# Reordering the first block of a scan kernel: weight copies, evacuations and transposes

**Profile.** How to read it: one execution, slowest core, us unless ns; L and a number is a source line. 1 busy time by engine, 2 the same in 40 slices (tenths; PEclk the granted TensorE clock), 3 DMA queues, 4 the chain that set the end, 5 groups by cost and what they waited for, 6 DMA issues and landing times. The chain is left out here.

```text
span 370.8 us, 5982 instructions; the slowest of 8 cores (365.6 to 370.8 us)
## 1 busy us (share of the span) xinstructions
PE 326.7 (88%) x2136; PEld 261.5 (71%) x2136; DVE 254.5 (69%) x465; ACT 192.3 (52%) x363; POOL 119.1 (32%) x171
## 2 busy tenths in 40 slices
PE   1558799999999999999999988964977899999994
PEld 1448677777777867778988864442753899999993
DVE  2468986889979986799598538987627265444424
ACT  2465275457654286336642487532636575556631
POOL 4356432301231122303122414312013266555530
PEclk9959899999999999999899999998899899999999
DMA  6993302032000057000800134000898457552201
GB/s 176 300 313 111 114 5 27 0 114 57 1 2 0 0 145 196 0 3 0 110 6 0 24 93 150 8 3 3 216 325 311 141 170 230 174 190 63 58 0 57
DMA packets 21157, 36.11 MB, mean 97 GB/s; under 512 B 4488, under 2 KB 6280, under 8 KB 20616
## 3 DMA queue, kind: packets, MB, share of 16 engines
q1 hardware_dynamic: 19016, 34.42, 30.2%
q0 software_dynamic: 2112, 1.31, 2.8%
HBM read 32.12 MB, written 4.92 MB: 100 GB/s over the span
## 5 line engine op out<-in xcount | busy, mean ns | idle before, releaser
L1032 PE MATMUL pj<-xt_hi,w_hi 128*128 128x512 f32 (+4 forms) x208 | 82.8, 398 | 11.0 <-ACT dt_heads L643 6.6
L1034 PE MATMUL pj<-xt_hi,w_lo 128*128 128x512 f32 (+4 forms) x208 | 74.2, 357 | 0.0
L1033 PE MATMUL pj<-xt_lo,w_hi 128*128 128x512 f32 (+4 forms) x208 | 74.0, 356 | 0.0
L605 ACT ACTIVATE raw<-pj 128x512 f32<-128x512 f32 (+1 forms) x46 | 23.4, 509 | 67.6 <-PE pj L1034 67.5
L1032 PEld LDWEIGHTS pj<-xt_hi,w_hi 128*128 128x128 f32 (+1 forms) x208 | 41.0, 197 | 20.0 <-POOL w_lo L457 10.9
L1033 PEld LDWEIGHTS pj<-xt_lo,w_hi 128*128 128x128 f32 (+1 forms) x208 | 41.1, 197 | 8.1 <-issue 3.5
L793 DVE SCALAR_TENSOR_TENSOR even_blocks<-raw,scan_vectors,even_blocks 128x256 f32<-128x256 f32 (+1 forms) x84 | 44.0, 586 | 1.7 <-ACT even_blocks L606 1.6
L1034 PEld LDWEIGHTS pj<-xt_hi,w_lo 128*128 128x128 f32 (+1 forms) x208 | 40.7, 196 | 5.8
L793 DVE SCALAR_TENSOR_TENSOR odd_blocks<-raw,scan_vectors,odd_blocks 128x512 f32<-128x512 f32 x54 | 38.3, 770 | 0.1
L1632 PE MATMUL gu_ps<-xt_hi,gu_w_hi 128*128 128x256 f32 x128 | 36.3, 283 | 0.9 <-DVE xt_lo L1549 0.9
L1634 PE MATMUL gu_ps<-xt_hi,gu_w_lo 128*128 128x256 f32 x128 | 36.2, 283 | 0.0
(11 more groups left out here) (226 smaller groups left out, 701.6 us busy)
## 6 DMA issues: line engine op xcount, KB each, us to landing
gu_w_raw<-in_w_gate SPq DMA_DIRECT2D x16, 256.0 KB, 3.7
gu_w_raw<-in_w_up SPq DMA_DIRECT2D x16, 256.0 KB, 4.8
dn_w_raw<-rotated_dram SPq DMA_DIRECT2D x16, 256.0 KB, 2.8
u_tiles<-in_u SPq DMA_DIRECT2D x3, 1024.0 KB, 9.8
odd_blocks<-in_w_in SPq DMA_DIRECT2D x10, 256.0 KB, 10.4
odd_blocks<-in_w_out SPq DMA_DIRECT2D x2, 1024.0 KB, 8.6
odd_blocks<-in_w_down SPq DMA_DIRECT2D x8, 256.0 KB, 7.8
rotated_dram<-odd_blocks SPq DMA_DIRECT2D x8, 256.0 KB, 2.8
```

The source lines that it names most:

```text
L605: nc.scalar.activation(raw[:, ci % NSL, HALO:HALO + size], src[:, 0:size], ACT.Copy)
L1032: nc.tensor.matmul(dst, w_hi[:, n, k, 0:m], hi[:, k], start=(k == 0), stop=False)
L1033: nc.tensor.matmul(dst, w_hi[:, n, k, 0:m], lo[:, k], start=False, stop=False)
L1034: ins = nc.tensor.matmul(dst, w_lo[:, n, k, 0:m], hi[:, k], start=False, stop=(k == KD - 1))
```

**Timings so far.**

| what | value |
|---|---|
| measured time, median of three | 376.38 us |
| profiled execution, its span | 372.64 us, 370.8 us |
| spans of the eight cores | 365.6 to 370.8 us |
| TensorE matmul busy | 326.7 us, 88% of the span |
| VectorE, ScalarE, GpSimd busy | 254.5, 192.3, 119.1 us |
| granted clock 10-15, 15-20, 20-25, 25-30, 30-35 us | 1.00, 0.83, 0.50, 0.64, 1.00 |
| granted clock 35-40, 40-45, 45-50, 50-55 us | 1.00, 0.72, 0.94, 1.00 |
| TensorE busy of each 5 us, 15-20, 20-25, 35-40, 40-45 us | 1.35, 2.06, 3.09, 3.19 us |

**Computes.**

```python
x = x + attn(layernorm(x))    # x: 1 x 2048 x 512
x = x + ffn(layernorm(x))

def attn(u):
    zxbcdt = u @ in_proj_w.T                      # z 1024, x 1024, B 128, C 128, dt 64
    z, xBC, dt_raw = split(zxbcdt)
    xBC = silu(causal_conv4(xBC) + conv_b)        # depthwise, 4 taps
    dt = softplus(dt_raw + dt_bias); A = -exp(A_log)
    y = chunked_scan(xh, dt, A, B, C) + xh * D    # state carried along the sequence
    yn = rmsnorm(y * silu(z)) * norm_weight
    return yn @ out_proj_w.T
```

**Patch.** ScalarE: after weight tile 3 it takes the exponentials of A and goes on to the block at once; the copies of weight tiles 4 to 10 stand between the evacuations of the first block. GpSimd: the low parts of weights 3 and 4 come ahead of the second root (the inverse deviation of block 1's tokens), the others follow with two tiles' more lead. In the first block the four transposes of the next block's tokens, with their high and low parts, stand at places 4, 6, 8 and 9 instead of 2, 4, 6 and 8; the last low part comes behind the last convolution.

```diff
+NEXT_AT = [{4: 0, 6: 1, 8: 2, 9: 3}] + [{2: 0, 4: 1, 6: 2, 8: 3}] * (NBK - 1)
+FIRST_LOW = 5
+WEIGHTS_AT = {1: (4,), 2: (5, 6), 3: (7, 8), 4: (9, 10)}
...
             root(0)
-            low_weights(0)
-            low_weights(1)
-            low_weights(2)
+            for n in range(3):
+                low_weights(n)
             for i in range(2):
                 head(0, i)
+            for n in range(3, FIRST_LOW):
+                low_weights(n)
             root(1)
             for b in range(NBK + 1):
                 for i in range(len(TILES[b])):
-                    if b == 0 and i + 3 < NM:
-                        low_weights(i + 3)
+                    if b == 0 and i + FIRST_LOW < NM:
+                        low_weights(i + FIRST_LOW)
...
-            for n in range(2, NM):
+            for n in range(2, 4):
                 high_weights(n)
-                if n == 3:
-                    act.wait_ge(vec_in, 16)
-                    nc.scalar.activation(aneg, aneg, ACT.Exp).then_inc(a_exp, 1)
-                    nc.scalar.activation(aneg_row, aneg_row, ACT.Exp).then_inc(a_exp, 1)
+            act.wait_ge(vec_in, 16)
+            nc.scalar.activation(aneg, aneg, ACT.Exp).then_inc(a_exp, 1)
+            nc.scalar.activation(aneg_row, aneg_row, ACT.Exp).then_inc(a_exp, 1)
...
+                    if b == 0:
+                        for n in WEIGHTS_AT.get(i, ()):
+                            high_weights(n)
                     evacuate(b, i - 1)
...
-                    if i % 2 == 0:
-                        high_part(b + 1, i // 2 - 1)
+                    if i in NEXT_AT[b]:
+                        high_part(b + 1, NEXT_AT[b][i])
...
-                        low_part(b + 1, i // 2 - 1)
+                        if i in NEXT_AT[b]:
+                            low_part(b + 1, NEXT_AT[b][i])
                         if i == 6:
                             finish_dt(b)
                         conv(b, i // 2 - 1)
...
                     if i == 9:
                         conv(b, 4)
+                        if i in NEXT_AT[b]:
+                            low_part(b + 1, NEXT_AT[b][i])
                         weights_to_end(b)
...
-                    if b < NBK and i % 2 == 0 and i >= 2:
-                        transpose_norm(b + 1, i // 2 - 1)
+                    if b < NBK and i in NEXT_AT[b]:
+                        transpose_norm(b + 1, NEXT_AT[b][i])
```

**After the run.** Change in run time: +1.6%.

The changed kernel takes 381.84 us (median of four runs, 381.78 to 383.16) against 376.36 us before (374.7 to 376.52): 1.0163 of before, 95% interval 1.0114 to 1.0212, so 5.5 us slower. On a second chip, where the kernel before takes 372.13 us, it takes 378.52 us: 1.0211, interval 1.0161 to 1.0261. All ratios here leave out the runs in which the cores of one die showed a lower clock than those of the other (one of the four above, two of ten with the last low part put ahead), and they are not the quotients of the medians, which would be 1.0146 and 1.0172, inside the two intervals. The profiled execution before (372.64 us) was a quicker one than its timed runs, so the spans of the two profiles lie further apart than the times do.

The account below looks back on a forecast made before the run. TensorE was taken to bound the kernel behind the first block. The sum was 376.4 + 3.3 (second block starting late) + 1.7 (lower clock after idle), given as about 381.2 us, range 378.0 to 383.5.

Parts of the forecast that it names:

- the two terms: TensorE's second block: start 3.3 us late, plus 1.7 us for products at the lower clock after the idle.
- the first term: TensorE starts its second block at about 49 instead of 45.67 us, 3.3 us late, waiting for VectorE's last low part.
- What bounds the kernel behind the first block: TensorE from 45 to 180 us, largest named matmul wait 0.8 us; nothing later has slack to take a delay back.
- What the early part gives: First block: TensorE's 6.59 us idle mostly goes, products 3 and 4 come 4 to 6 us earlier, then TensorE outruns VectorE.
- Order on VectorE, +3.3 us: Last low part behind convolution pair, statistics and single convolution: low parts complete at 49 against 44.7, second block 3.3 us late.
- new wait 1.3 us: On VectorE in the first block, a new wait of some 1.3 us for the later first transposes.
- 0.9 us was to go from the second convolution pair: VectorE, first block: 0.9 us within the second pair, part of about 3.8 us to come off.
- Clock, +1.7 us: After some 5 us of TensorE idle ahead of its second block, 1.5 to 2 us counted for the lower clock.
- The other side: VectorE's waits vanish, VectorE paces later blocks and finishes this one 3 us earlier: about 374.5 us; faster given 0.09.

**Why the prediction was right.**

The prediction gave 381.2 us (378.0 to 383.5) and the kernel took 381.84 us, 5.5 us over before. The direction and the two terms are as forecast; that the number is met within 0.6 us is in part luck, since the first term was about 1 us too small and the traces have the scan 6.6 us late at its end. The terms as written, 376.4 + 3.3 + 1.7, also add up to 381.4 and not 381.2. The main cause of the loss: in VectorE's list the last low part of the next block's tokens (the difference that the second block's first product waits for) moved behind a convolution pair, the statistics and the last convolution, so that TensorE, which bounds everything up to about 175 us, starts its second block at 48.5 instead of 44.1 us (medians of the cores). With that one low part put back ahead of the statistics, the start came at 44.9 us and the time was 0.6% over before instead of 1.6 to 2.1%. The rest of the loss is TensorE's lower clock behind the wait, 1.6 to 1.8 us.

- *What bounds the kernel behind the first block.* Forecast: TensorE, so any delay of the second block's start stays in the time. Seen: 4.4 us at the start, plus 1.8 us of clock to the first evacuation, are still 6.6 us at the last evacuation of the scan's blocks ahead of a core's own tokens. TensorE's largest named wait behind the start is 0.8 us. With only the transposes and their high and low parts moved, the second block started at 52.3 us and the time was 2.6% over before.
- *What the early part gives.* Forecast: the 6.59 us of idle mostly go and products 3 and 4 come 4 to 6 us earlier. Seen, slowest core against slowest core: product 3 at 21.0 instead of 26.95, product 4 at 25.3 instead of 29.2. Forecast too: little comes of it, as VectorE's work is hardly less. With the changed order of weight copies and weight subtractions alone, and the transposes where they were, the time was 1.002 of before (0.9988 to 1.0052): TensorE's idle time turned into waits for VectorE (4.50 and 3.84 us on one core).
- *Order on VectorE, +3.3 us.* Forecast from the slowest core before: low parts complete at 49 us, new wait 1.3 us. Seen: 48.2 us and a wait of 1.50 us on the slowest core after. The median start over the cores moved by 4.4 us, so the term is about 1 us short. The step that made it short is the figure of before that the shift was counted from: on the forecast's core the last product of the first block ran at the lower clock (a granted 0.72 at 40 to 45 us) and held the second block back to 45.67 us, though its low parts were ready at 44.7; on six of the eight cores that product ran at 1.00 and the block waited only for the low part. Counted from one completion of the low parts to the other, 44.7 to 49, the forecast's own figures give 4.3 us. On that same core the start did go from 45.67 to 49.01 us, 3.3 us as forecast, but that is luck: its statistics of the second block's tokens started 1.2 us earlier in this execution (15.36 instead of 16.53 us), and counted from there its start moved by 4.5 us. Within the sum, 0.9 us was to go from the second convolution pair; it was 0.4 (3.33 to 2.94 us).
- *Clock, +1.7 us.* Forecast: 5 us of idle ahead of the block, 1.5 to 2 us lost at the lower clock. Seen: 5.7 us of idle, a granted 0.50 to 0.88 between 45 and 55 us, most of the first product at the lower clock, on one core a little more than it (a matmul every 0.43 us instead of 0.23). With TensorE kept busy through the gap by 38 matmuls whose result is thrown away the clock stayed at 1.00 and 1.6 to 1.8 us came back, at the same start. The Trainium skill, "TensorE: Matmul & The Clock Gate", section "What's actually happening", has it that the slow state is the default and that activity lifts it; the traces here agree, 1.00 with the gap filled on all cores, and 0.52 and 0.80 in the two stretches of 5 us without on one of them.
- *What was not forecast.* The denser weight subtractions on GpSimd held VectorE up. Its four scalings of block 1's tokens took 3.85 us instead of 2.86: two of them, not one, took 1.5 us instead of 0.53 (3.8 against 2.86 us on every core). The inverse deviations that these scalings need also come 0.3 us later (a wait of 1.83 instead of 1.49 us, median), behind the two weight subtractions put ahead of them. VectorE starts its dt work 1.2 us earlier than before (median), 0.8 of it because the statistics started earlier; by these rows, an estimate, it would be about 1 us more without the second meeting.
- *The other side.* VectorE, not TensorE, would have had to pace the later blocks, and the time would be near 374.5 us. The changed kernel rules that out: VectorE, done with the first block, idles 9.97 us until TensorE's dt rows of the second, and the delay stays whole. The kernel before had VectorE idle 1.29 us at the same place.

What stays open: how much of the 5.5 to 6.4 us the clock of the late stages adds or takes. In the first chip's profiles it was 0.92 after against 1.00 before (300 to 365 us, mean of the cores), in the second chip's profile of the changed kernel 1.00. There the scan ended 6.3 us later than in the profile of before and the time was 6.4 us up, as if the late stages added nothing. The runs of before on the first chip (376.4 us) were 3.7 us over their own profiled execution and some 4 us over the other chips, and no trace of them is kept. No run here isolates it.

**What to carry to other kernels.**

When the head of a stage is sped up, follow the last operand that the next stage's first instruction needs and count what now stands ahead of it in its engine's list; here a late place cost 4.4 us, and the 6.59 us of idle taken away earlier in the stage gave back nothing that could be measured. Idle time of 5.5 to 7.1 us on TensorE right ahead of a dense stage was paid twice, once as the wait and once as slow matmuls behind it (1.8 us); 1.7 to 1.9 us of idle was paid once. Size such a shift on all cores, from one event to the same event, and not on the slowest core alone.

**What the runs showed of the hardware.**

- A VectorE instruction can stand still for most of a GpSimd instruction that it meets. A VectorE tensor_scalar of 128x512 (f32, SBUF to SBUF) takes 0.53 us alone and 1.49 to 1.51 us when it meets a GpSimd subtraction of 128x512 (1.27 us). The line of the changed kernel (core 5), then that of before (core 6), each min/median/max in ns:

```profile
L780 DVE TENSOR_SCALAR u_tiles<-u_tiles,mean_var,rstd x4: 533/1024/1511, 19.3 to 21.7; 128x512 f32<-128x512 f32 x4
```

```profile
L774 DVE TENSOR_SCALAR u_tiles<-u_tiles,mean_var,rstd x4: 531/532/1489, 20.8 to 23.1; 128x512 f32<-128x512 f32 x4
```

  With the order of the weight work alone changed, one convolution step of 0.47 us that met a GpSimd subtraction took 1.51 us, and one of the kernel before took 1.52. The Trainium skill, "SBUF — State Buffer", section "SBUF: two separate sides", describes the port pair that the two engines share as an exclusive lock, held for the full instruction; the trace agrees, 0.53 us of its own and about 1 us of the other's 1.27.
- The granted clock can fall after TensorE is busy again. With 24 matmuls thrown into the front of the gap, 2.69 us of idle were left on core 0; the first matmul of the next stage still ran fast (0.45 us) and the third slow (0.63 us), and nothing was saved. With 38, spread so that no idle stretch of the gap was over 1.41 us on any core, the whole term was saved.
- One length of idle did not always have one outcome. In the kernel before, all eight cores idle 2.1 us at the same place of the first block, ahead of its last product; on six the granted clock at 40 to 45 us is 1.00, on two it is 0.79 and 0.72. With the last low part put ahead, four cores with 1.71 to 1.88 us of idle kept the upper clock and four with 3.05 us lost it.
